# Attention result transposed by VectorE squares and a DMA round trip in place of TensorE

## What was changed

For maps 0 to 13 VectorE transposes `pre` in squares of 32x32 in one instruction at the start of a step, behind the last combine and ahead of the first row maximum. A DMA stores the squares to DRAM, four DMAs load them with the square rows and columns exchanged, and the relu reads the result from SBUF. The relu moves from k = 2 to k = 6, the residual behind GpSimd's scaling of the values, the statistics from k = 1 to k = 2, and x has five slots. The last two maps are still turned by TensorE. TensorE's query projection now waits for the copy of the values only.

```diff
...
 EPS_COL = 1e-9
 EPS_BN = 1e-5
 EPS_LN = 1e-5
-XSLOTS = 4
+XSLOTS = 5
+SQ = 32
 BV, BT, GAMMA, BETA, MEAN, VAR = range(6)
 
 
-def attention_kernel(nc, x, adj, wq_rep, vectors, out):
+def attention_kernel(nc, x, adj, wq_rep, vectors, shuffle, out):
     B, C, N = x.shape
     REP = wq_rep.shape[1]
     D = REP // 3
...
     NR, NO, NL = len(RECIP_GROUPS), len(OUT_GROUPS), len(LAST_GROUPS)
     HALVES = [slice(0, BANK), slice(BANK, N)]
     LAST = B - 1
+    QUADS = P // SQ
+    RUN = N // QUADS
+    SHUFFLED = LAST - 1
     assert C == P and N == 2 * BANK and NB == 8 and REP <= P and B >= 4 and B % 2 == 0
 
     with ExitStack() as ctx:
...
         col_sum = sb("col_sum", [P, NB])
         col_inv = sb("col_inv", [P, NB])
         pre = sb("pre", [P, NB, C])
+        squares = sb("squares", [P, QUADS, NB, SQ])
+        shuffled = sb("shuffled", [P, 2, QUADS, NB, SQ])
         y_sb = sb("y_sb", [P, 2, N])
         stats = sb("stats", [P, 2, 2, 6])
         last_stats = sb("last_stats", [P, NL, 6])
...
         col_eps_done = sem("col_eps_done")
         col_inv_done = sem("col_inv_done")
         pre_done = sem("pre_done")
+        squares_done = sem("squares_done")
+        squares_saved = sem("squares_saved")
+        shuffle_loaded = [sem(f"shuffle_loaded{i}") for i in range(2)]
         turned = sem("turned")
         relu_done = sem("relu_done")
         resid_done = sem("resid_done")
...
 
         @block.sync
         def _(sp):
+            def load_next(b):
+
+                sp.wait_ge(resid_done, b + 1)
+                sp.dma_start(x_sb[:, b % XSLOTS, :], x[b + XSLOTS]).then_inc(x_loaded[b % XSLOTS], 16)
+
+            def save_squares(b):
+
+                sp.wait_ge(squares_done, b + 1)
+                if b >= 2:
+
+                    sp.wait_ge(shuffle_loaded[b % 2], 16 * QUADS * (b // 2))
+                sp.dma_start(shuffle[b % 2].rearrange("q b c n -> (q b) (c n)"),
+                             squares[:, :, :, :].rearrange("p c k a -> p (c k a)")).then_inc(squares_saved, 16)
+
+            def load_shuffled(b):
+
+                sp.wait_ge(squares_saved, 16 * (b + 1))
+                if b >= 2:
+
+                    sp.wait_ge(relu_done, b - 1)
+                for c in range(QUADS):
+                    sp.dma_start(shuffled[c * SQ:(c + 1) * SQ, b % 2, :, :, :].rearrange("p q k a -> p q (k a)"),
+                                 shuffle[b % 2, :, :, c, :].rearrange("q b n -> b q n")
+                                 ).then_inc(shuffle_loaded[b % 2], 16)
+
+            def store(b):
+                sp.wait_ge(norm_done, b + 1)
+                sp.dma_start(out[b], y_sb[:, b % 2, :]).then_inc(stored[b % 2], 16)
+
             sp.dma_start(x_sb[:, 0, HALVES[0]], x[0][:, HALVES[0]]).then_inc(first_half_loaded, 16)
             sp.dma_start(wq_sb[:, :], wq_rep).then_inc(wq_loaded, 16)
             sp.dma_start(x_sb[:, 0, HALVES[1]], x[0][:, HALVES[1]]).then_inc(x_loaded[0], 16)
...
             for b in range(1, XSLOTS):
                 sp.dma_start(x_sb[:, b, :], x[b]).then_inc(x_loaded[b], 16)
             for b in range(LAST):
-                if b + XSLOTS < B:
-
-                    sp.wait_ge(resid_done, b + 1)
-                    sp.dma_start(x_sb[:, b % XSLOTS, :], x[b + XSLOTS]).then_inc(x_loaded[b % XSLOTS], 16)
-                sp.wait_ge(norm_done, b + 1)
-                sp.dma_start(out[b], y_sb[:, b % 2, :]).then_inc(stored[b % 2], 16)
+                if b < SHUFFLED:
+                    save_squares(b)
+                if b >= 1 and b - 1 + XSLOTS < B:
+                    load_next(b - 1)
+                if b < SHUFFLED:
+                    load_shuffled(b)
+                if b >= 1:
+                    store(b - 1)
+            store(LAST - 1)
 
             sp.wait_ge(last_norm, 1)
             sp.dma_start(out[LAST][:, HALVES[0]], y_sb[:, LAST % 2, HALVES[0]]).then_inc(last_stored, 16)
...
                 add_bias(s + 1, 1)
                 if s + 2 < B:
                     split_x(s + 2)
-                add_residual(s - 1)
                 if s >= 2:
                     root(s - 2)
                 scale_values(s + 1, 0)
                 scale_values(s + 1, 1)
+                add_residual(s - 1)
             root(LAST - 2)
             add_residual(LAST - 1)
             root(LAST - 1)
...
                 p = b % 2
                 if b >= 2:
                     act.wait_ge(stored[p], 16 * (b // 2))
-                act.wait_ge(turned, b + 1)
-                act.activation(y_sb[:, p, :], turn_ps[:, :], ACT.Relu, bias=bn_shift[:, 0:1]).then_inc(relu_done, 1)
+                if b < SHUFFLED:
+
+                    act.wait_ge(shuffle_loaded[p], 16 * QUADS * (b // 2 + 1))
+                    act.activation(y_sb[:, p, :].rearrange("p (k q a) -> p q k a", k=NB, q=QUADS),
+                                   shuffled[:, p, :, :, :], ACT.Relu, bias=bn_shift[:, 0:1]).then_inc(relu_done, 1)
+                else:
+                    act.wait_ge(turned, 1)
+                    act.activation(y_sb[:, p, :], turn_ps[:, :], ACT.Relu,
+                                   bias=bn_shift[:, 0:1]).then_inc(relu_done, 1)
 
             def last_relu_of(g):
                 if g == 0:
...
                         copy_vt(s + 1, 1)
                         if s + 2 < B:
                             round_x(s + 2)
-                    if k == 2:
-                        relu(s - 1)
                     if k == 3 and s + 2 < B:
                         round_q(s + 2)
+                    if k == 6:
+                        relu(s - 1)
             relu(LAST - 1)
             for g in range(NL):
                 last_relu_of(g)
...
                 dve.wait_ge(col_inv_done, done)
                 if g == 0 and b >= 1:
 
-                    dve.wait_ge(turned, b)
+                    if b <= SHUFFLED:
+                        dve.wait_ge(squares_done, b)
+                    else:
+                        dve.wait_ge(turned, 1)
                 for j in range(lo, hi):
                     step = dve.scalar_tensor_tensor(pre[:, j, :], att[:, j - lo, 0:C], col_inv[:, j:j + 1],
                                                     vt[:, b % 2, j, C:2 * C], ALU.mult, ALU.add)
                 step.then_inc(pre_done, 1)
+
+            def turn_squares(b):
+
+                dve.wait_ge(pre_done, NO * (b + 1))
+                if b >= 1:
+                    dve.wait_ge(squares_saved, 16 * b)
+                dve.transpose(squares[:, :, :, :].rearrange("p c k a -> p k c a"),
+                              pre[:, :, :].rearrange("p k (c b) -> p k c b", c=QUADS)).then_inc(squares_done, 1)
 
             def statistics(b):
                 dve.wait_ge(resid_done, b + 1)
...
                     row_recip(1, 1)
             for s in range(1, LAST):
                 combine(s - 1, 2)
+                turn_squares(s - 1)
                 for k in range(NB):
                     row_max(s + 1, k)
                     if k == 0:
                         row_recip(s, 2)
                         scale_last_values(s)
-                    if k == 1 and s >= 2:
+                    if k == 2 and s >= 2:
                         statistics(s - 2)
                     if k == 3:
                         if s >= 2:
...
             def project(b):
 
 
-                if b >= 3:
-                    pe.wait_ge(relu_done, b - 2)
-                else:
-                    pe.wait_ge(vt_copied, 2 * b)
+                pe.wait_ge(vt_copied, 2 * b)
                 pe.wait_ge(x_lo_done, b)
                 for cols in HALVES:
                     o = turn_ps[0:REP, cols]
...
 
             def turn(b):
 
-                pe.wait_ge(vt_copied, 2 * min(b + 3, B))
+                pe.wait_ge(vt_copied, 2 * B)
                 pe.wait_ge(pre_done, NO * b + NO)
                 for j in range(NB):
                     done = pe.transpose(turn_ps[:, j * P:(j + 1) * P], pre[:, j, :], ident[:, :])
...
                         values_and_adj(s + 1, 1)
                     if k == 3:
                         attend(s, 2)
-                        turn(s - 1)
                     if k == 4:
                         attend(s, 3)
                         if s + 2 < B:
...
     adj = nc.dram_tensor("adj", [channels, channels], F32, kind="ExternalInput").ap()
     wq_rep = nc.dram_tensor("wq_rep", [channels, 3 * queries], F32, kind="ExternalInput").ap()
     vectors = nc.dram_tensor("vectors", [channels, len(VECTORS)], F32, kind="ExternalInput").ap()
+    shuffle = nc.dram_tensor("shuffle", [2, P // SQ, SQ, P // SQ, n * SQ // P], F32, kind="Internal").ap()
     out = nc.dram_tensor("out", [maps, channels, n], F32, kind="ExternalOutput").ap()
-    attention_kernel(nc, x, adj, wq_rep, vectors, out)
+    attention_kernel(nc, x, adj, wq_rep, vectors, shuffle, out)
     return nc
 
 
```

## The program it belongs to

```python
def layer(x, wq, wv, bv, wt, bt, gamma, beta, bn_mean, bn_var):   # x: (128, 128, 1024) f32
    x_q = einsum('dc,bcn->bnd', wq, x)
    x_k = einsum('dc,bcn->bdn', wq, x)
    attn = softmax(einsum('bnd,bdm->bnm', x_q, x_k), axis=-1)
    attn = attn / (1e-9 + attn.sum(axis=1, keepdims=True))
    x_v = einsum('dc,bcn->bdn', wv, x) + bv
    x_r = einsum('bdn,bnm->bdm', x_v, attn)
    t = einsum('dc,bcn->bdn', wt, x - x_r) + bt
    t = (t - bn_mean) * rsqrt(bn_var + 1e-5) * gamma + beta
    return x + relu(t)
out = layernorm(x + layer(x, ...), axis=-1)
```

## Baseline

| what | value |
|---|---|
| time, median of 3 (lowest, highest) | 395.12 us (394.37, 395.79) |
| span of the profiled execution, slowest core | 394.2 us |
| spans of the 8 cores | 391.2 to 394.2 us |
| PE busy | 381.0 us, 97% |
| DVE busy | 290.6 us, 74% |
| ACT busy | 247.1 us, 63% |
| POOL busy | 150.8 us, 38% |
| share of PE in the chain that ended last | 94% |
| mean granted TensorE clock, slowest core | 0.987 of full speed |
| DMA, mean over the span | 44 GB/s |

### Its profile

How to read it: one execution, slowest core, us unless ns; L and a number is a source line. 1 busy time by engine, 2 the same in 40 slices (tenths; PEclk the granted TensorE clock), 3 DMA queues, 4 the chain that set the end, 5 groups by cost and what they waited for, 6 DMA issues and landing times.

```text
span 394.2 us, 8319 instructions; the slowest of 8 cores (391.2 to 394.2 us)
## 1 busy us (share of the span) xinstructions
PE 381.0 (97%) x2943; PEld 360.5 (91%) x2943; DVE 290.6 (74%) x554; ACT 247.1 (63%) x364; POOL 150.8 (38%) x126
## 2 busy tenths in 40 slices
PE   6899999999999999999999999999999999999992
PEld 5689899999999999999999999999999999999992
DVE  2676876859688695968869596886958688695845
ACT  4587776584858657484865748486575847656311
POOL 1244235170623517062361705336170532615141
PEclk9799999999999999999999999999999999999998
DMA  6100001002003030200303011030301103010112
GB/s 184 41 3 0 2 2 53 2 2 91 17 0 109 2 106 2 76 32 2 108 0 108 2 62 47 0 109 2 106 2 53 55 2 109 0 55 2 54 55 106
DMA packets 5367, 17.41 MB, mean 44 GB/s; under 512 B 848, under 2 KB 976, under 8 KB 5328
## 3 DMA queue, kind: packets, MB, share of 16 engines
q1 hardware_dynamic: 5184, 16.64, 12.2%
q10 hardware_dynamic: 144, 0.26, 0.2%
HBM read 8.51 MB, written 8.39 MB: 43 GB/s over the span
## 4 chain that ended last, share of the span: by engine, by line
PE 94%; DVE 2%; DMA 1%; issue 1%; ACT 1%; DVEq 0%; SPq 0%; POOLq 0%; ACTq 0%
PE att_ps L706 58%; PE score_ps L680 15%; PE turn_ps L695 4%; PE turn_ps L696 4%; PE turn_ps L697 4%; PE turn_ps L755 3%; PE turn_ps L649 2%; PE turn_ps L650 2%; PE turn_ps L648 2%; DMA x_sb<-x 1%; PE score_ps L669 1%; DVE neg_max L436 0%; DVE last_stats L529 0%; ACT probs L347 0%; DVE y_sb L514 0%
## 5 line engine op out<-in xcount | busy, mean ns | idle before, releaser
L706 PEld LDWEIGHTS att_ps<-values,probs 128*128 128x128 f32 x2048 | 245.5, 191 | 9.3
L706 PE MATMUL att_ps<-values,probs 128*128 128x129 f32 x2048 | 246.4, 275 | 0.0
L347 ACT ACTIVATE probs<-score_ps,neg_max 128x1024 f32<-128x1024 f32 x128 | 142.8, 1116 | 76.7 <-DVE neg_max L436 76.7
L436 DVE TENSOR_REDUCE neg_max<-score_ps 128x1 f32<-128x1024 f32 x128 | 154.9, 1220 | 23.6 <-PE score_ps L680 23.1
L680 PE MATMUL score_ps<-qb,qa 96*128 96x512 f32 x256 | 84.5, 420 | 0.9 <-ACT probs L347 0.4
L257 POOL TENSOR_TENSOR values<-vt,values 128x512 f32<-128x512 f32 (+1 forms) x30 | 25.0, 833 | 130.0 <-DVE values L465 130.0
L241 POOL TENSOR_TENSOR vt<-vt,value_bias 128x512 f32<-128x512 f32 x32 | 40.9, 1280 | 78.7 <-ACT vt L337 78.7
L680 PEld LDWEIGHTS score_ps<-qb,qa 96*128 96x128 f32 x256 | 40.4, 192 | 3.2 <-issue 1.6
L337 ACT COPY vt<-turn_ps 128x1024 f32<-128x1024 f32 x32 | 32.4, 1011 | 16.7 <-PE turn_ps L697 16.7
L490 DVE SCALAR_TENSOR_TENSOR pre<-att_ps,col_inv,vt 128x128 f32<-128x128 f32 x128 | 37.6, 346 | 6.3 <-DVE col_inv L484 2.8
L695 PE MATMUL turn_ps<-w_hi,x_hi 128*128 128x256 f32 x128 | 38.2, 298 | 1.7 <-DVE w_lo L449 1.5
(11 more groups left out here) (69 smaller groups left out, 258.1 us busy)
## 6 DMA issues: line engine op xcount, KB each, us to landing
x_sb<-x SPq DMA_DIRECT2D x15, 512.0 KB, 5.2
out<-y_sb SPq DMA_DIRECT2D x15, 512.0 KB, 2.9
x_sb<-x SPq DMA_DIRECT2D x2, 256.0 KB, 3.8
out<-y_sb SPq DMA_DIRECT2D x1, 256.0 KB, 2.1
out<-y_sb ACTq DMA_DIRECT2D x1, 256.0 KB, 2.3
adj_sb<-adj SPq DMA_DIRECT2D x1, 64.0 KB, 4.6
wq_sb<-wq_rep SPq DMA_DIRECT2D x1, 48.0 KB, 2.8
vec<-vectors SPq DMA_DIRECT2D x1, 3.0 KB, 4.7
```

What stands on the lines that cost most here:

```text
L347: act.activation(probs[:, p, k, :], score_ps[:, k % 2, :], ACT.Exp, bias=neg_max[:, p, k:k + 1], accum_out=row_sum[:, p, k:k + 1]).then_in ...
L436: dve.tensor_reduce(neg_max[:, b % 2, k:k + 1], score_ps[:, k % 2, :], AX.X, ALU.max, negate=True).then_inc(max_done, 1)
L706: done = pe.matmul(att_ps[:, (b * NO + g) % 2, at:at + VW], probs[:, b % 2, i, j * P:(j + 1) * P], values[:, b % 2, i, :], start=(i == 0 a ...
```

## Expected

The prediction took TensorE as the bound before, then a loop delayed by VectorE's transpose, 0.7 us in each of 14 steps: 395.1 + 10 + 1.5 (end), about 406 us, range 388 to 417; slower 0.74.

## Timing with the edit

The kernel now needs 4.4% more time.

The changed kernel takes 412.73 us (median of 4 runs, 412.62 to 412.83), the kernel before 395.46 us in the same rounds: a ratio of 1.0441, 95% interval 1.0427 to 1.0456, or 17.3 us slower. The profiled execution has a span of 411.1 us on its slowest core, the cores lie between 410.1 and 411.1 us, and the granted TensorE clock is 0.994 of full speed there.

A forecast was written before the change was run, and what follows sets the result against it.

The forecast's parts named there:

- TensorE bounds the kernel, and without other bounds 12 us would come back: Eight TensorE transposes (0.87 us) ahead of the fifth score product, in a gapless chain: 14 x 0.87 = 12 us back.
- The other side: 385 us if the transpose is short: VectorE's transpose much shorter than a maximum, or more play: TensorE stays the bound, 385 us; faster by over 0.3%: 0.20.
- The transpose costs 1.3 us with its wait: VectorE pass between last combine and row maximum: 1.22 us like a maximum, plus about 0.1 us wait, 1.3 us.
- 0.7 us later per step: Exponential of k = 2 0.9 us later, less 0.2 us in hand: fifth score product 0.7 us later, 14 steps add 10 us.
- TensorE going faster doesn't shorten the loop: Behind the fifth product, query projection, its rounding and VectorE's unbroken work until the next combine close the loop; faster TensorE doesn't shorten it.
- 1 to 2 us at the end for the later residual: At the end the later residual holds VectorE ahead of the last map's value scaling, estimated 1 to 2 us.
- The round trip is hidden: The DMA round trip has most of a step until the relu at k = 6 and should be hidden.

## Afterwards

### Why the prediction was right in direction and short in size

The main cause of the 17.3 us is where VectorE's transpose stands: 1.25 us ahead of the first row maximum, in a loop of VectorE, ScalarE and TensorE that had no play. With the same pass moved behind the fourth maximum, where VectorE idled, the kernel took 398.5 us in place of 412.7 us, at the same VectorE busy time (314.9 and 314.7 us) and with the same DMA round trip. A smaller part is GpSimd: the later VectorE operation that scales the last values now runs beside GpSimd's bias addition and takes twice as long. The prediction said the first of this, not the second: forecast 406 us, measured 412.7 us, slower in both. The times even flatter it: the profiled core of the changed kernel had a higher clock in its first 20 us (1.00 against 0.83) and got 1.9 us back there, so behind the start the change costs 18.9 us.

- "TensorE bounds the kernel, and without other bounds 12 us would come back." TensorE did have no gap before, but with seven of the eight transposes left out of the kernel before, and nothing else changed, it took 394.9 instead of 395.6 us. The step stayed at 23.10 us against 23.12 us, since ScalarE's copy of vt, rounding of x and exponential take 3.21 us between the last value product and the fifth score product, and TensorE waits 0.48 us for them. A busy share of 97% was two routes of equal length, and taking work from one gives next to nothing. The Trainium skill (Perfetto Trace Analysis, Identifying the Most-Contended Engine) says to optimize the most-contended engine first, and to judge TensorE's headroom by its weight loads, not by its products. By weight loads too TensorE was the busiest (91%, VectorE 74%), and here that didn't pay: 0.7 us in all for 0.76 us less work in each of 14 steps.
- "The other side: 385 us if the transpose is short." That way is not what the runs showed. With the pass cut to 0.31 us the kernel took 402.9 us, and with it moved out of the loop 398.5 us.
- "The transpose costs 1.3 us with its wait." Right: 1.25 + 0.17 us, less 0.08 us of overlap with the next maximum (194.94 + 1.25 against 196.11). The Trainium skill (Vector Engine (DVE) Microarchitecture Reference, The reshape front-end and per-opcode configuration) says that the transpose sustains one element per cycle per lane; the trace fits that in so far as the transpose took 1.25 us for 1,024 columns, and a maximum over as many 1.22 us.
- "0.7 us later per step." The failed step: it was 1.33 us (24.45 against 23.12 us). The term was mis-sized twice. The play of the fifth score product was taken as 0.2 us and was 0.04 us: the prediction compared the exponential's end, 197.4 us, with 197.91 us, but the product started at 197.66 us, and it had to wait for the read of the row sums behind the exponential as well (197.28 to 197.48 us). And the delayed scaling of the last values, which the forecast passed over as unchanged (0.42 us before), ran beside GpSimd's bias addition and took 0.89 us in most steps. The two errors, 0.16 and 0.47 us, are the whole of the 0.63 us by which the step was missed. With the terms measured: 1.25 + 0.17 - 0.08 + 0.47 - 0.38 (ScalarE's old idle time) - 0.04 = 1.39 us, 0.06 us above what was measured. With GpSimd held back until the scaling was done, it took 0.43 us, most steps 24.0 us, and the kernel 409.0 us. So this overlap is 3.7 of the 17.3 us by the times, and 4.7 of the 16.4 us that the change adds between the first rounding of q and the last, where a later start doesn't count.
- "TensorE going faster doesn't shorten the loop." Right in the direction: putting all eight transposes back into the changed kernel made it 417.4 us, 4.7 us and not 12 us more, and the step 0.17 us longer for 0.87 us of transposes. That the loop closes through the query projection and VectorE's work until the next combine fits too: from the exponential of k = 2 to the first rounding of q it was 5.36 us before and 5.34 us after, from there to the last combine 10.68 us in both.
- "1 to 2 us at the end for the later residual." From the last rounding of q to the end 56.3 us after and 53.8 us before, 2.5 us more, so a little over the forecast. The mechanism is the one forecast: VectorE waits 2.04 us for GpSimd's residual ahead of the last scaling, which starts 35.7 us behind that rounding in place of 33.1 us. From there to the end it is 20.6 us after and 20.7 us before. A normalisation in that stretch, which took 0.81 us, takes 2.76 us beside the next residual, but it costs nothing on balance: behind it VectorE waits 0.70 us for TensorE in both kernels.
- "The round trip is hidden." Right: the store lands in 4.0 us and a load in 3.5 us (medians), and ScalarE's waits name neither.

Lines of the end after the change, timeline of DVE and of POOL, and then the end before:

```profile
388.97 1.29 DVE L556 BATCH_NORM_STATS2 stats<-y_sb 128x6 f32<-128x512 f32 x2 [2.04 <-POOL y_sb L305]
...
390.50 0.43 DVE L520 TENSOR_TENSOR values<-vt,values 128x256 f32<-128x256 f32 x1 [0.17 <-DVE values L513]
...
392.10 2.76 DVE L573 TENSOR_SCALAR y_sb<-y_sb,mean_var,rstd 128x1024 f32<-128x1024 f32 x1 [0.80 <-POOL rstd L318]
...
400.23 0.16 DVE L530 TENSOR_SCALAR col_sum<-att_ps 128x1 f32<-128x1 f32 x1 [0.70 <-PE att_ps L763]
```

```profile
391.96 2.35 POOL L305 TENSOR_TENSOR y_sb<-y_sb,x_sb 128x1024 f32<-128x1024 f32 x1
```

```profile
373.51 0.42 DVE L472 TENSOR_TENSOR values<-vt,values 128x256 f32<-128x256 f32 x1 [0.17 <-DVE values L465]
...
384.42 0.16 DVE L482 TENSOR_SCALAR col_sum<-att_ps 128x1 f32<-128x1 f32 x1 [0.70 <-PE att_ps L706]
```

Open: what makes VectorE pause 0.35 us longer in a few steps of the changed kernel. That a kernel with the pass behind the fourth maximum would get below 395 us once ScalarE's route of 3.2 us is shortened is a guess; it wasn't tried.

### What to carry to other kernels

An engine that is 97% busy with no gaps may still have a second route of the same length beside it. Before work is taken off it, follow back what each of its products waits for, even where it waits zero, and compare the arrival with the start: here the awaited exponential left 0.04 us of play. Work that moves to a less busy engine should go where that engine idles for others (in the changed kernel VectorE idled 1.2 us for an exponential and then 2.2 us for the rounded q), not ahead of the operation that starts the next chain; the difference here was 14 us for one moved line. And when VectorE is delayed, look at which GpSimd passes its operations on SBUF (the on-chip memory of the engines) will now meet.

### What the runs showed of the hardware

- GpSimd beside VectorE: a VectorE product of two SBUF tensors over 256 columns takes 0.43 us alone. When it starts inside a GpSimd pass it ends 0.27 to 0.29 us behind that pass in all the cases on the profiled cores (with the pass cut short, residual to 171.41, product to 171.70; in the changed kernel, bias addition to 198.42, product to 198.70), so it takes 0.52 to 1.54 us by how early in the pass it starts. A VectorE normalisation of 1,024 columns in SBUF takes 2.76 us beside a GpSimd pass of 2.35 us, and 0.81 us alone. The maxima, which read PSUM (TensorE's result memory), stay at 1.18 to 1.23 us. The Trainium skill (GPSIMD Engine Reference, Specifications) says that GpSimd shares its SBUF interfaces with VectorE and contends with instructions of two SBUF inputs or in a 2-port mode. The runs agree for the product, which has two SBUF inputs; the normalisation has one large input, and no run shows in which mode it ran.
- The 32x32 transpose, SBUF to SBUF with one input, took 1.245 to 1.247 us in all 14 steps of the changed kernel, although GpSimd's residual ran over it in 13 of them (194.51 to 196.91 us over 194.94 to 196.19 us).
